# A fetched quad's two coefficient halves: two matmuls into the same PSUM columns, and one addition instead of two

## The diff under test

Each matmul of a fetched quad that covered both halves (16 columns into two separate windows) becomes two matmuls of 8 columns with the same left operand, into the same 8 columns of PSUM, so that the halves are summed there. VectorE then makes one addition for a quad instead of two, and the counts of additions that the engines wait on change with it.

```diff
         if p:
             pairs.append(n)
-            n += 2 * GATHERED
+            n += GATHERED
...
                     for i in range(GATHERED):
                         window = acc[0:WIDE + 1, 0, bass.ds(bases[i], REG)]
-                        for part in range(2):
-                            if ADDS_PAIR[p] + 2 * i + part > 0:
-                                dve.wait_ge(added, ADDS_PAIR[p] + 2 * i + part)
-                            at = (2 * i + part) * REG
-                            nc.vector.scalar_tensor_tensor(
-                                window, psum[0:WIDE + 1, PAIR_BANK + p % 2, at:at + REG], 1.0 / COEF_UNIT, window,
-                                ALU.mult, ALU.add).then_inc(added, 1)
+                        if ADDS_PAIR[p] + i > 0:
+                            dve.wait_ge(added, ADDS_PAIR[p] + i)
+                        nc.vector.scalar_tensor_tensor(
+                            window, psum[0:WIDE + 1, PAIR_BANK + p % 2, i * REG:(i + 1) * REG], 1.0 / COEF_UNIT,
+                            window, ALU.mult, ALU.add).then_inc(added, 1)
...
                     if p >= 2:
-                        pe.wait_ge(added, ADDS_PAIR[p - 2] + 2 * GATHERED)
+                        pe.wait_ge(added, ADDS_PAIR[p - 2] + GATHERED)
...
-                                to = psum[0:wide, PAIR_BANK + p % 2, 2 * i * REG:2 * (i + 1) * REG].rearrange(
-                                    "m (a w) -> m a w", a=2)
-                                last = nc.tensor.matmul(
-                                    to[:, :, at:at + WIN],
-                                    lhsT=ring[:, p % SLOTS, 4 * i + k, part * (WIDE + 1):part * (WIDE + 1) + wide],
-                                    rhs=pick_coef[:, p % 2, :, 4 * i + k, :],
-                                    start=k == 0 and part == 0, stop=k == 3 and part == 2, skip_group_check=True)
+                                to = psum[0:wide, PAIR_BANK + p % 2, i * REG + at:i * REG + at + WIN]
+                                for half in range(2):
+                                    last = nc.tensor.matmul(
+                                        to, lhsT=ring[:, p % SLOTS, 4 * i + k, part * (WIDE + 1):part * (WIDE + 1) + wide],
+                                        rhs=pick_coef[:, p % 2, half, 4 * i + k, :],
+                                        start=k == 0 and part == 0 and half == 0,
+                                        stop=k == 3 and part == 2 and half == 1, skip_group_check=True)
```

## The program it belongs to

```python
def _gat_conv(h_in, src, dst, eattr, W, a_src, a_dst, We, a_e, b, n_nodes):
    h = h_in @ W
    alpha = leaky_relu((h @ a_src)[src] + (h @ a_dst)[dst] + eattr @ We @ a_e)
    m = segment_max(alpha, dst)
    ea = exp(alpha - m[dst])
    coef = ea / segment_sum(ea, dst)[dst]
    return segment_sum(h[src] * coef[:, None], dst) + b      # the sum
```

## Baseline

| | |
|---|---|
| median of three runs | 2476.71 us (2471.44 to 2477.62) |
| the profiled execution's own time | 2470.59 us |
| its span in the profile | 2468.9 us |
| PE busy | 1790.2 us (73%) |
| DVE busy | 1705.2 us (69%) |
| POOL busy | 925.6 us (37%) |
| ACT busy | 526.4 us (21%) |

### Its profile

How to read it: one execution, slowest core, us unless ns; L and a number is a source line. 1 busy time by engine, 2 the same in 40 slices (tenths; PEclk the granted TensorE clock), 3 DMA queues, 4 the chain that set the end, 5 groups by cost and what they waited for, 6 DMA issues and landing times. The chain is left out here.

```text
span 2468.9 us, 50956 instructions
## 1 busy us (share of the span) xinstructions
PE 1790.2 (73%) x18592; PEld 1305.5 (53%) x18592; DVE 1705.2 (69%) x5447; ACT 526.4 (21%) x920; POOL 925.6 (37%) x859
## 2 busy tenths in 40 slices
PE   3777689588748429563899875739998665699886
PEld 1333444243324228562777755627776555477765
DVE  7999711511251564688999848889998478899874
ACT  6444300211130100101333220013332200233221
POOL 2000000000010000571877727727777276477760
PEclk9999999798869855555999975569999755699987
DMA  1333300000000022683444418924443287244430
GB/s 73 112 112 115 125 1 1 0 1 0 1 0 0 7 98 69 194 273 101 114 117 115 116 50 219 287 65 116 116 116 103 72 250 233 72 120 116 112 84 27
DMA packets 130428, 241.03 MB, mean 98 GB/s; under 512 B 35487, under 2 KB 47950, under 8 KB 129358
## 3 DMA queue, kind: packets, MB, share of 16 engines
q1 hardware_dynamic: 85758, 173.53, 22.6%
q0 software_dynamic: 25440, 45.06, 7.6%
q10 hardware_dynamic: 19056, 20.23, 2.8%
HBM read 201.91 MB, written 36.82 MB: 97 GB/s over the span
## 5 line engine op out<-in xcount | busy, mean ns | idle before, releaser
L1335 POOL DMA_INDIRECT sum_ring<-h_tab,gather_row x720 | 783.5, 1088 | 373.8 <-issue 237.0
L1740 PE MATMUL psum<-sum_key_hot,sum_lo_coef 128*128 128x200 bf16 x3456 | 398.0, 265 | 63.2 <-issue 40.2
L1703 PE MATMUL psum<-sum_table,nodes 128*81 128x240 f32 x1800 | 424.3, 370 | 0.0
L1740 PEld LDWEIGHTS psum<-sum_key_hot,sum_lo_coef 128*128 128x128 f16 x3456 | 333.1, 116 | 123.0 <-DVE sum_key_hot L1476 55.7
L1633 ACT ACTIVATE sum_table<-psum 128x500 f32<-128x500 f32 x432 | 253.6, 587 | 604.1 <-PE psum L1740 598.4
L1476 DVE TENSOR_SCALAR sum_key_hot<-iota_key,scan_b 128x200 bf16<-128x200 bf16 x1728 | 362.9, 279 | 27.5 <-PE psum L1740 26.1
L1659 PE MATMUL psum<-as_parts,sum_table 128*128 128x25 bf16 x7344 | 231.5, 183 | 153.1 <-DVE sum_table L1379 152.4
L1466 DVE TENSOR_TENSOR sum_lo_coef<-sum_lo_hot,coef 128x512 f16<-128x512 f16 x864 | 322.3, 412 | 0.1
L1659 PEld LDWEIGHTS psum<-as_parts,sum_table 128*128 128x128 bf16 x7344 | 211.9, 104 | 173.0 <-issue 172.9
L1703 PEld LDWEIGHTS psum<-sum_table,nodes 128*81 128x81 f32 x1800 | 253.9, 153 | 60.4
L475 PE MATMUL psum<-adj,parts 128*128 128x512 bf16 (+1 forms) x1225 | 249.8, 360 | 0.0
(11 more groups left out here) (325 smaller groups left out, 1745.0 us busy)
## 6 DMA issues: line engine op xcount, KB each, us to landing
sum_table<-e_lo SPq DMA_DIRECT2D x204, 384.0 KB
sum_lo_hot<-d_lo SPq DMA_DIRECT2D x216, 256.0 KB
d_lo<-adj_lo_hot SPq DMA_DIRECT2D x102, 256.0 KB
sum_ring<-h_tab,gather_row POOLq DMA_INDIRECT x720
attr<-in_attr ACTq DMA_DIRECT2D x6, 1088.0 KB
h_tab<-sum_table ACTq DMA_DIRECT2D x3, 1525.0 KB
xT<-in_xT ACTq DMA_DIRECT2D x1, 1562.5 KB, 7.6
temp<-in_x SPq DMA_DIRECT2D x6, 256.0 KB, 5.6
```

Source lines behind the costliest of these rows:

```text
L1335: nc.gpsimd.indirect_dma_start(out=ring[:, p % SLOTS, k, :], out_offset=None, in_=h_tab, in_offset=bass.IndirectOffsetOnAxis(ap=at, axis=0 ...
L1703: last = nc.tensor.matmul(psum[0:WIDE + 1, OUT_BANK + b % 2, 0:BATCH * REG], lhsT=nodes[:, h, 0:WIDE + 1], rhs=table[:, b % 2, h].rearrang ...
L1740: last = nc.tensor.matmul(to[:, :, at:at + WIN], lhsT=lo_coef[:, c % COEF_RING, part, :, k], rhs=key_hot[:, c % SUM_KEY_RING, k].rearrange ...
```

## Timing with the edit

The kernel now needs 1.0% more time.

The changed kernel took 2499.20 us (median of four runs, 2496.54 to 2505.15) against 2474.44 us for the kernel before (now also four runs), a ratio of 1.0103 with a 95% interval of 1.0078 to 1.0128: slower, by about 25 us. The spans of the two profiled executions differ by 27.0 us (2495.9 against 2468.9).

A forecast was written before the change was run, and what follows sets the result against it. The prediction took GpSimd's gathers to bound each stage: 7 us of TensorE's extra work remains over three stages, less 3 us from fewer slow matmuls, sum +4 us, giving 2481 us, 80% range 2470 to 2495 us.

The forecast's parts named there:

- GpSimd's gathers set the end of a stage, TensorE and VectorE have slack in it: Aggregation stages: neither engine sets a stage's end; GpSimd's gathers do, and TensorE idles 5.01 and 4.17 us before late pairs.
- TensorE's extra matmuls, 0.9 us a pair, mostly vanish in the waits for gathers: Fetched pairs on TensorE: about 80 us more work in all, of which about 7 us remain over three stages.
- The 0.9 us for a stage's last pair: End of each aggregation stage: TensorE's extra work in the last pair stays on the path, 0.9 us.
- as much where the last wait lies one pair earlier: Late in a stage: another 0.9 us of TensorE's extra work remains if its last wait comes one pair earlier.
- Slow matmuls after an idle TensorE are won back, 3 us: Late pairs on TensorE: coming later it idles less, so fewer matmuls run slow; some 1 us a stage back.
- 192 gathers at about 1.37 us make 263 us, and most of VectorE's gain vanishes in the waits for them: GpSimd's gathers after the first freed slot: they fix a stage's length, hiding most of VectorE's 40 us saved.
- A pace of TensorE over 9.6 us a pair would overrun the gathers, 2495 us: Slower case, pairs on TensorE: if a pair takes over 9.6 us, TensorE outlasts the gathers and the kernel takes 2495 us.

## Afterwards

### Why the prediction was wrong

The prediction forecast 2481 us, with a range up to 2495; 2499 us lies outside.

A *stage* is the sum of one convolution, a *pair* two fetched quads with eight gathers, and the *chain* of a stage its 192 gathers after the first freed slot. A *weighting* is VectorE's multiplication of a tabled quad's one-hots with the edge weights (L1466, two operations back to back, 0.67 us).

- *GpSimd's gathers set the end of a stage, TensorE and VectorE have slack in it: right.* In both kernels no gather of a chain waits for a slot. With six of eight gathers for a pair the kernel before fell by 1.7%, and the changed kernel became 7 us faster than the kernel before with the same cut.
- *TensorE's extra matmuls, 0.9 us a pair, mostly vanish in the waits for gathers: right.* 48 short matmuls took 1.59 us for a pair instead of 0.87 for 24, and with the matmuls split alone the kernel took 2466.9 us against 2468.8, no difference. The first pair of a stage did lie on the path, 1.0 to 1.3 us each instead of the 0.9 us forecast, with a granted clock of 0.50 during all three. The 0.9 us for a stage's last pair, and as much where the last wait lies one pair earlier, do not show: from a stage's last gather to the next stage's first it took 1.2 us more and 0.0 us less, and from the last gather of all to the end 2.0 us less.
- *Slow matmuls after an idle TensorE are won back, 3 us: wrong.* TensorE came later but idled more, 44.4 us before fetched matmuls instead of 35.5.
- *192 gathers at about 1.37 us make 263 us, and most of VectorE's gain vanishes in the waits for them: this step failed.* It took the gathers' pace as a constant of GpSimd, and the sum has no term for a change of it; that term measured 21.8 us, as the pace rose from 1.39 to 1.43 us on average. The trace of the kernel before has gathers of 0.94 and of 1.40 us side by side. Their pace depends on what VectorE does as each one starts, and the change took work out of VectorE. With the additions halved alone, and no matmul touched, the kernel took 2497.1 us, ratio 1.0112.
- *A pace of TensorE over 9.6 us a pair would overrun the gathers, 2495 us: near the time, but not what happened.* In mid-stage the changed kernel built five pairs in 45.0 us, 9.0 us a pair, against 46.0 us before, and it waited for rows only towards the end of a stage.

The main cause: with two additions fewer for a pair, VectorE holds up more gathers, and gathers are what a stage waits for. The chains of gathers became 21.8 us longer, of 27.0 us between the two spans.

How fewer additions do that is a matter of phase. Additions from PSUM let gathers through: the 63 gathers of the kernel before that started in a tabled quad's addition (L1501), and the 51 of the changed kernel that started in a fetched pair's (L1513), were held 1 ns on average. The weighting of one-hots, with two inputs from SBUF, does not: a gather, which takes its row numbers from SBUF, is held until the weighting it starts in ends, 382 ns on average before and 301 after, in 184 and in 314 cases. The Trainium skill, "SBUF — State Buffer", section "Who interferes with whom", says that a VectorE instruction with two SBUF inputs contends with a GpSimd instruction that reads SBUF; the trace agrees, with the 1.52 us of a gather that started 0.04 us into a weighting.

From the end of the weighting ahead of a pair to the start of the next one it was 2.78 us before and is 2.36 us now (medians), 0.42 us less for the two additions. A gather freed as a weighting ends is followed by others 1.25 and 2.49 us later. Before, the one at 2.49 us started ahead of the next weighting and went through, and the following one came after it. Now it falls into the weighting, is freed as that ends, and mostly steps with the quads from there. One pair of the kernel before, VectorE and then GpSimd:

```profile
1302.51 0.74 DVE L1466 TENSOR_TENSOR sum_lo_coef<-sum_lo_hot,coef 128x512 f16<-128x512 f16 x2
...
1304.09 0.90 DVE L1515 SCALAR_TENSOR_TENSOR gat_acc<-psum,gat_acc 81x20 f32 x4 [0.39 <-issue]
...
1305.94 0.75 DVE L1466 TENSOR_TENSOR sum_lo_coef<-sum_lo_hot,coef 128x512 f16<-128x512 f16 x2
```

```profile
1302.80 1.40 POOL L1335 DMA_INDIRECT sum_ring<-h_tab,gather_row  x1 [0.30 <-issue]
1304.50 0.95 POOL L1335 DMA_INDIRECT sum_ring<-h_tab,gather_row  x1 [0.30 <-issue]
1305.76 0.94 POOL L1335 DMA_INDIRECT sum_ring<-h_tab,gather_row  x1 [0.30 <-issue]
```

One of the changed kernel:

```profile
1309.34 0.74 DVE L1466 TENSOR_TENSOR sum_lo_coef<-sum_lo_hot,coef 128x512 f16<-128x512 f16 x2
...
1310.93 0.48 DVE L1513 SCALAR_TENSOR_TENSOR gat_acc<-psum,gat_acc 81x20 f32 x2 [0.39 <-issue]
...
1312.36 0.75 DVE L1466 TENSOR_TENSOR sum_lo_coef<-sum_lo_hot,coef 128x512 f16<-128x512 f16 x2
```

```profile
1309.64 1.40 POOL L1335 DMA_INDIRECT sum_ring<-h_tab,gather_row  x1 [0.30 <-issue]
1311.34 0.95 POOL L1335 DMA_INDIRECT sum_ring<-h_tab,gather_row  x1 [0.30 <-issue]
1312.59 1.34 POOL L1335 DMA_INDIRECT sum_ring<-h_tab,gather_row  x1 [0.30 <-issue]
```

The third gather starts 0.18 us ahead of the weighting in the first case and 0.23 us into it in the second. The counts bear this out. Where the weighting ahead of a pair held a gather, the one behind it held one too in 7 of 75 pairs before, in 47 of 70 after. The first, second and third weighting behind a pair holds a starting gather in 20%, 19% and 20% of the pairs before, in 66%, 71% and 93% after, in 85%, 92% and 98% with the additions halved alone, and in 15%, 19% and 19% with the matmuls split alone.

The net figure hides a gain. Over the three chains, what the 576 gathers took beyond 0.943 us each rose from 83 to 105 us. But 23.5 of the 83 us before were eight gathers near the starts of the chains that were held 2.1 to 3.1 us each; the changed kernel has one of that kind, 3.3 us.

Not tried: a filler of 0.42 us in the place of the two additions, which would tell the length of that stretch from the additions as such. So it is shown by experiment that the missing additions cause the loss; that they do it by phase is read from the traces alone. Splitting the weighting into two shorter stretches did not help (2491.9 us for the changed kernel, ratio 1.0100 against 1.0103 without it; 2545.0 us for the kernel before, ratio 1.0316). In the kernel before, a key mask (L1476) then follows directly and the hold often goes on, in one case to 1.01 us; in the changed kernel most holds got shorter, 0.20 instead of 0.30 us on average, but more gathers were held.

### What to carry to other kernels

Where GpSimd issues gathers on the path that sets the end, their pace is not a constant: compare their shortest and longest times, and look which VectorE instruction runs as the long ones start. Taking work from VectorE can then cost time, if that work was what let the gathers through; and whether a change of a few tenths of a microsecond helps depends on how two periods fall together, which a sum of busy times does not show. Fewer gathers on the path help whatever the phase: with six of a pair's eight issued, which leaves out rows that the result needs and so only shows the room, the kernel before took 1.7% less.

### What the runs showed of the hardware

- An indirect gather issued by GpSimd took 0.94 us alone, and mostly 1.1 to 1.4 us, up to 1.6, if it started while VectorE multiplied two SBUF operands in the changed kernel; one that started in an addition from PSUM was not held (1 ns on average).
- If a key mask (L1476, bf16 from SBUF to SBUF) follows the multiplication directly, the hold can go on: 1.01 us over a weighting, two key masks and a second weighting, and seven gathers of the kernel before were held some 3 us, the time of two quads. In that kernel, where something else followed, none of 145 was held over 0.1 us past the weighting.
- It goes the other way too: key masks that started 0.15 to 0.45 us after a gather's start took 261 ns on average in the changed kernel, those that started 0.75 to 0.95 us after it 379 ns. As more gathers fell in step with them, the mean of all rose from 279 to 303 ns.
- Splitting 16-column matmuls into two of 8 with the same weights doubled the weight loads (2,160 to 4,320) and took 0.72 us more for 24 more matmuls, 30 ns each.
